# Expert weights by DMA per block, 20 early blocks, and a new order of power and store on GpSimd

**Profiler page.** One profiled execution on the slowest core, in us unless ns is written; L12 is line 12 of the kernel. 1 busy time (PEld: TensorE's weight loads), 2 busy tenths in 40 slices (PEclk: granted clock), 3 DMA queues, 4 the chain that ended last, 5 costly groups with the idle time before them and its releaser, 6 DMA issues.

```text
span 620.5 us, 12357 instructions
## 1 busy us (share of the span) xinstructions
PE 559.8 (90%) x3285; PEld 260.4 (42%) x3286; DVE 434.0 (70%) x1005; ACT 413.5 (67%) x919; POOL 209.5 (34%) x356
## 2 busy tenths in 40 slices
PE   3598999999999999999989999999997769999980
PEld 1122333343343333334324433433334659887770
DVE  4689888888888888889778898887714624443341
ACT  2018778777867877786677677677793837776730
POOL 9203003033230603423151333305123165555552
PEclk8559999999999999999999999999998979999976
DMA  4702511610441261054117204609002511111100
GB/s 140 173 1 93 132 36 53 164 42 20 137 87 35 87 153 38 20 139 84 37 50 163 63 14 131 98 1 324 3 1 74 156 45 50 41 41 39 45 25 1
DMA packets 44168, 47.11 MB, mean 76 GB/s; under 512 B 11453, under 2 KB 35393, under 8 KB 44114
## 3 DMA queue, kind: packets, MB, share of 16 engines
q1 hardware_dynamic: 40210, 41.88, 26.2%
q0 software_dynamic: 2272, 4.24, 2.0%
q10 hardware_dynamic: 1632, 0.39, 0.3%
HBM read 30.28 MB, written 16.27 MB: 75 GB/s over the span
## 4 chain that ended last, share of the span: by engine, by line
PE 65%; DVE 10%; POOL 10%; issue 6%; DMA 3%; SPq 3%; ACT 1%; POOLq 0%; DVEq 0%
PE st_bank L548 19%; PE pv_bank L554 19%; PE s_bank L538 17%; POOL out_dram L1400 6%; DVE maxima L892 4%; POOL out_rstd L1411 3%; PE misc L502 2%; PE misc L567 2%; DVE probs L1218 2%; DVE out_stats L1224 1%; DMA q_stack<-shift_t 1%; DVE out_mean_var L1227 1%; POOL routed_rows L1306 1%; PE misc L586 1%; PE misc L522 1%
## 5 line engine op out<-in xcount | busy, mean ns | idle before, releaser
L892 DVE TENSOR_REDUCE maxima<-s_bank 128x1 f32<-128x512 f32 x512 | 329.5, 682 | 72.8 <-PE s_bank L538 67.6
L769 ACT ACTIVATE probs<-st_bank 128x512 f32<-128x512 f32 x512 | 282.5, 596 | 99.7 <-PE st_bank L548 89.9
L538 PE MATMUL s_bank<-k_stack,q_stack 96*128 96x512 bf16 x512 | 201.6, 396 | 13.9 <-DMA q_stack<-split_parts 10.1
L548 PE MATMUL st_bank<-q_stack,k_stack 128*128 128x512 bf16 x512 | 194.3, 384 | 3.6 <-ACT probs L769 2.3
L554 PE MATMUL pv_bank<-probs,v_stack 128*32 128x512 f32 x1024 | 135.7, 604 | 0.0
L548 PEld LDWEIGHTS st_bank<-q_stack,k_stack 128*128 128x128 bf16 x512 | 49.9, 99 | 145.0 <-ACT probs L769 75.1
L1341 POOL CAST shift<-maxima 128x16 bf16<-128x16 f32 x32 | 6.3, 196 | 229.0 <-DVE maxima L892 229.0
L538 PEld LDWEIGHTS s_bank<-k_stack,q_stack 96*128 96x128 bf16 x512 | 50.3, 99 | 68.8 <-DVE maxima L892 24.9
L864 ACT ACTIVATE probs<-s_bank,probs 128x128 f32<-128x128 f32 x156 | 44.6, 368 | 24.6 <-PE s_bank L697 17.6
L1400 POOL DMA_INDIRECT out_dram<-probs x39 | 40.4, 1035 | 52.9 <-DVE out_var L1229 46.7
L1218 DVE TENSOR_SCALAR probs<-probs,out_mean_var,out_rstd 128x128 f32<-128x128 f32 x39 | 13.5, 346 | 57.8 <-POOL out_rstd L1411 57.8
(11 more groups left out here) (134 smaller groups left out, 509.0 us busy)
## 6 DMA issues: line engine op xcount, KB each, us to landing
k_stack<-split_parts SPq DMA_DIRECT2D x96, 96.0 KB
q_stack<-split_parts SPq DMA_DIRECT2D x96, 96.0 KB
split_parts<-qk_parts SPq DMA_DIRECT2D x24, 256.0 KB, 2.1
routed_rows<-pad_rows SPq DMA_DIRECT2D x8, 325.0 KB
probs<-routed_rows SPq DMA_DIRECT2D x39, 65.0 KB, 1.8
xt_in<-in_x_t_dram SPq DMA_DIRECT2D x8, 256.0 KB, 2.8
x_in<-in_x_dram SPq DMA_DIRECT2D x8, 256.0 KB, 3.3
split_parts<-qk_parts SPq DMA_DIRECT2D x16, 128.0 KB, 2.0
```

The lines of the kernel that those rows point to most:

```text
L538: nc.tensor.matmul(bank[:, :], q_stack[0:ROWS_S, par, h, i * P:(i + 1) * P], k_stack[0:ROWS_S, par, h, :], start=True, stop=True).then_inc ...
L548: nc.tensor.matmul(bank[:, :], k_stack[:, par, h, i * P:(i + 1) * P], q_stack[:, par, h, :], start=True, stop=True).then_inc(st_filled, 1)
L769: nc.scalar.activation(probs[:, n % 2, j, i, :], bank_of(st_bank, j, i)[0][:, :], ACT.Exp, scale=SCALE).then_inc(exp_done, 1)
L892: nc.vector.reduce_max(maxima[:, n % 2, j * TILES + i:j * TILES + i + 1], bank_of(s_bank, j, i)[0][:, :], AXIS_X).then_inc(s_reduced, 1)
```

**Old kernel.**

- time, median of 3 runs: 623.0 us (622.15 to 623.54)
- the profiled execution's own time: 622.22 us
- its span in the profile: 620.5 us
- mean granted TensorE clock: 0.946
- busy over the span: TensorE, VectorE, ScalarE, GpSimd: 90%, 70%, 67%, 34%
- TensorE, windows 515 to 525 and 535 to 545 us: 10.00 of 10 us busy
- TensorE, window 505 to 515 us: 9.09 of 10 us busy, granted clock 0.60
- DMA, windows 475 to 485 and 485 to 495 us: share 0.59 and 0.61

**Task.**

```python
def _L0_ffn_ref(x, gate_w, w1, b1, w2, b2):
    x_flat = x.reshape(-1, D)
    router_probs = jax.nn.softmax(x_flat @ gate_w, axis=-1)
    expert_idx = jnp.argmax(router_probs, axis=-1)
    expert_w = jnp.take_along_axis(router_probs, expert_idx[:, None], axis=1)[:, 0]
    out = jnp.zeros_like(x_flat)
    for e in range(NUM_EXPERTS):
        h = jax.nn.gelu(x_flat @ w1[e] + b1[e], approximate=False)
        y = h @ w2[e] + b2[e]
        sel = expert_idx == e
        out = out + jnp.where(sel, expert_w, 0.0)[:, None] * y
    return out.reshape(Bb, Ss, D)
x = L0_attn_x
x = _layernorm(x + _L0_attn_ref(x, L0_attn_w_qkv, L0_attn_b_qkv, L0_attn_w_o, L0_attn_b_o), axis=-1)
x = _layernorm(x + _L0_ffn_ref(x, L0_ffn_gate_w, L0_ffn_w1, L0_ffn_b1, L0_ffn_w2, L0_ffn_b2), axis=-1)
```

**Modification.** Each block's first weights come by a DMA of its own from HBM into one of 8 buffers, instead of one load of all experts and a copy on ScalarE for each block. Gelu reads its bias from the table of all experts, at an offset from a register, so the bias copy goes too. The row buffers move to the memory of `v_stack`. The early blocks become 20 instead of 8, and are spread over the filling places anew; the DMA queue waits for fewer products of the attention before the first load. On GpSimd a step now first takes block k's power and then stores block k-1.

```diff
-        w1_all = q_stack[:, 0, :, :].rearrange("p h l -> p (h l)").bitcast(F32).rearrange(
-            "p (e f) -> p e f", e=EXPERTS)
+        NX = 8
+        w1_now = q_stack[:, 0, :, :].rearrange("p h l -> p (h l)").bitcast(F32).rearrange(
+            "p (a f) -> p a f", a=NX)
...
+        block_rows = v_stack[:, 0].rearrange("p t h w -> p (t h w)")[:, 0:NX * ROW].rearrange(
+            "p (a r) -> p a r", a=NX)
...
-        EARLY = NX
+        EARLY = 20
...
-        FILLING = {"proj": (0, 1), "x1T": (2,), "logits": (3,), "counts": (4, 5, 6)}
-
-        PADDING = [0, 0, 0, 2, 4, 5, 6, 7, EXPERTS]
+        FILLING = {"proj": (0, 1, 2), "x1T": (3, 4), "logits": (5, 6, 7), "counts": tuple(range(8, EARLY_STEPS))}
+
+        PADDING = [0, 0, 0, 2, 4, 5, 6, 7] + [EXPERTS] * (EARLY + 1 - 8)
...
-                sp.dma_start(w1_all, w1.rearrange("e d f -> d e f")).then_inc(experts_loaded, 16)
...
-                sp.wait_ge(pv_done, BATCHES * GROUPS)
+                sp.wait_ge(pv_done, (BATCHES - 1) * GROUPS)
...
                     sp.dma_start(block_rows[:, buf], scratch[bass.ds(row, P), :]).then_inc(rows_loaded[buf], 16)
+                    e = sp.value_load(expert_of[0:1, k:k + 1] if isinstance(k, int) else expert_of[0:1, bass.ds(k, 1)],
+                                      min_val=0, max_val=EXPERTS - 1)
+                    sp.dma_start(w1_now[:, buf], w1[bass.ds(e, 1)].rearrange("a d f -> (a d) f")
+                                 ).then_inc(w1_loaded[buf], 16)
...
                         pe.wait_ge(turn_copied, k + 1)
-                        pe.wait_ge(w1_copied, k + 1)
+                        pe.wait_ge(w1_loaded[buf], (turn + 1) * 16)
...
-                                                  w1_now[:, par, c * P:(c + 1) * P], block_t[:, par, :],
+                                                  w1_now[:, buf, c * P:(c + 1) * P], block_t[:, par, :],
...
-                def copy_w1(k, par):
-
-                    e = act.value_load(expert_of[0:1, k:k + 1] if isinstance(k, int)
-                                       else expert_of[0:1, bass.ds(k, 1)], min_val=0, max_val=EXPERTS - 1)
-                    if not (isinstance(k, int) and k < 2):
-                        act.wait_ge(gelu_done, k - 1)
-                    nc.scalar.activation(b1_now[:, par, :], b1_t[:, bass.ds(e, 1), :].rearrange("p a c -> p (a c)"),
-                                         ACT.Copy).then_inc(b1_copied, 1)
-                    nc.scalar.activation(w1_now[:, par, :], w1_all[:, bass.ds(e, 1), :].rearrange("p a f -> p (a f)"),
-                                         ACT.Copy).then_inc(w1_copied, 1)
...
-                        act.wait_ge(b1_copied, k + 1)
+                        e = act.value_load(expert_of[0:1, k:k + 1] if isinstance(k, int)
+                                           else expert_of[0:1, bass.ds(k, 1)], min_val=0, max_val=EXPERTS - 1)
...
-                                ACT.Gelu, bias=b1_now[:, par, c:c + 1])
+                                ACT.Gelu, bias=b1_t[:, bass.ds(e, 1), c])
...
                     par = m % 2
+                    if block_at(i, m, 0):
+                        k, _, _ = block_at(i, m, 0)
+                        pool.wait_ge(z_var, k + 1)
+                        if not (isinstance(k, int) and k < 2):
+                            pool.wait_ge(out_ready, k - 1)
+                        stand_apart(pool)
+                        nc.gpsimd.tensor_tensor(out_rstd[:, par:par + 1], out_var[:, par:par + 1], minus_half[:, 0:1],
+                                                ALU.pow).then_inc(z_rstd, 1)
                     if block_at(i, m, 1):
                         k, buf, _ = block_at(i, m, 1)
                         pool.wait_ge(out_ready, k + 1)
...
-                    if block_at(i, m, 0):
-                        k, _, _ = block_at(i, m, 0)
-                        pool.wait_ge(z_var, k + 1)
-                        if not (isinstance(k, int) and k < 2):
-                            pool.wait_ge(out_ready, k - 1)
-                        stand_apart(pool)
-                        nc.gpsimd.tensor_tensor(out_rstd[:, par:par + 1], out_var[:, par:par + 1], minus_half[:, 0:1],
-                                                ALU.pow).then_inc(z_rstd, 1)
```

More of the change, by code:

```diff
@@ L213, in build @@
         probs_flat = probs[:, :, :, :, :].rearrange("p a g t l -> p (a g t l)")
-        NX = 8
-        widths = {"block_rows": NX * ROW, "block_t": 2 * P, "w1_now": 2 * FF, "hidden_t": 2 * FF,
-                  "b1_now": 2 * FCH, "z_now": 2 * D, "out_rows": 2 * D}
+        block_rows = v_stack[:, 0].rearrange("p t h w -> p (t h w)")[:, 0:NX * ROW].rearrange(
+            "p (a r) -> p a r", a=NX)
+        widths = {"block_t": 2 * P, "hidden_t": 2 * FF, "z_now": 2 * D, "out_rows": 2 * D}
         starts, begin = {}, 0
@@ L223, in over_probs @@
             return probs_flat[:, starts[name]:starts[name] + widths[name]].rearrange("p (a x) -> p a x", a=count)
-        block_rows, block_t = over_probs("block_rows", NX), over_probs("block_t", 2)
-        w1_now, b1_now, hidden_t = over_probs("w1_now", 2), over_probs("b1_now", 2), over_probs("hidden_t", 2)
+        block_t, hidden_t = over_probs("block_t", 2), over_probs("hidden_t", 2)
         z_now, out_rows = over_probs("z_now", 2), over_probs("out_rows", 2)
@@ L237, in build @@
         turn_copied = sem("turn_copied")
-        w1_copied = sem("w1_copied")
-        b1_copied = sem("b1_copied")
+        w1_loaded = [sem(f"w1_loaded{i}") for i in range(NX)]
         hidden_filled = sem("hidden_filled")
@@ L664, in step @@
                         if isinstance(k, int) and k == 0:
-                            pe.wait_ge(experts_loaded, 4 * 16)
+                            pe.wait_ge(experts_loaded, 3 * 16)
                         e = pe.value_load(expert_of[0:1, k:k + 1] if isinstance(k, int)
@@ L689, in step @@
                     if block_at(i, m, 0):
-                        k, buf, _ = block_at(i, m, 0)
+                        k, buf, turn = block_at(i, m, 0)
                         par = m % 2
                         pe.wait_ge(turn_copied, k + 1)
-                        pe.wait_ge(w1_copied, k + 1)
+                        pe.wait_ge(w1_loaded[buf], (turn + 1) * 16)
                         if not (isinstance(k, int) and k < 2):
@@ L850, in step @@
                     if isinstance(i, int) and i * NX + m == 0:
-                        copy_w1(0, 0)
                         copy_turned(0, 0)
                     if block_at(i, m, -1):
-                        k, _, _ = block_at(i, m, -1)
-                        copy_w1(k, 1 - par)
-                        copy_turned(k, 1 - par)
+                        copy_turned(block_at(i, m, -1)[0], 1 - par)
                     if block_at(i, m, 0):
                         k, _, _ = block_at(i, m, 0)
-                        act.wait_ge(b1_copied, k + 1)
+                        e = act.value_load(expert_of[0:1, k:k + 1] if isinstance(k, int)
+                                           else expert_of[0:1, bass.ds(k, 1)], min_val=0, max_val=EXPERTS - 1)
                         act.wait_ge(hidden_filled, k + 1)
@@ L875, in tail @@
                             act.wait_ge(plan_step, EARLY_PLAN)
-                            act.wait_ge(experts_loaded, 4 * 16)
+                            act.wait_ge(experts_loaded, 3 * 16)
                         for k in FILLING.get(kind, ()):
```

**Outcome.** The edit saved 2.4% of the run time.

| | before | after |
|---|---|---|
| time, median | 622.75 us (622.15 to 623.54) | 607.79 us (606.73 to 609.22) |
| ratio, 95% interval | | 0.976 (0.9736 to 0.9785) |
| profiled execution's own time, its span | 622.22, 620.5 us | 608.25, 606.4 us |
| busy: TensorE, VectorE, ScalarE, GpSimd | 90%, 70%, 67%, 34% | 91%, 72%, 64%, 35% |

The change saves 15 us. The forecast was 602 us, with a range of 592 to 614.

The account below looks back on a forecast made before the run. GpSimd's chain was taken to bound the expert phase: from about 504 us, 35 stores at 2.55 (89 us) plus 8.5 us give a span near 601.5, with 1.7 us over it 603; 602 us was taken as likeliest, range 592 to 614.

Parts of the forecast that it names:

- its sum: Expert phase: start at about 504 us, 35 stores at 2.55 (89 us), then 8.5 us to the end, span near 601.5.
- The new pace: Expert phase after the reorder: TensorE's 2.51 us and GpSimd's bound meet, 2.55 us a block expected instead of 2.98.
- the bound of 2.5: GpSimd's own work per block: power 0.57, store 1.03 and at most 0.88 between them, 2.5 us in all.
- up to 0.88: GpSimd, between power and store: at most the 0.88 us seen before from the scaling's end to the store's start.
- The step that was off: Start of the sum: GpSimd has taken powers up to block 5, with about 35 stores left at about 504 us.
- 89 forecast: Expert phase from about 504 us to the last store's start: about 35 stores at 2.55 us, 89 us.
- 35 periods of 2.55: Stores left on GpSimd at about 504 us, about 35, each taking 2.55 us.
- 8.5 forecast: End of the kernel: the same 8.5 us as before from the last store's start to the end.
- two loads of 1.1 us a block: DMA-issuing queue: row loads follow by 1.13 us, so two loads a block cost 2.3 us, still under 2.5.
- eight weight loads among the paddings: DMA-issuing queue, early blocks: they put block 8's rows at about 502 us, not much earlier than before.
- a partial cover for the scatter's 5 us: GpSimd's scatter of about 5 us would be partly hidden behind the 20 early blocks.
- ScalarE's relief: ScalarE loses its weight copies, which do not set the pace; worth nothing by itself.

**Why the forecast held, and where its sum was off.**

**The main cause: GpSimd's order.** Before, GpSimd stored block k-1 and then took block k's power. The scaling waited for that power, and the next store for the scaling, so power, scaling, the 0.88 us from the scaling's end to the store's start, and the store stood in one ring of 2.98 us a block. With the power first the store drops out of the ring. Put alone into the kernel before, this order took it from 623.8 to 607.6 us; taken out of the changed kernel, it put the time back to 624.2 us, with stores 2.98 us apart. In both settings it is worth about 16 us, and the whole change 15.

**The new pace was foreseen in size, but in the changed kernel something else sets it.** The forecast said that TensorE's 2.51 us a block would take over, and counted 2.55. With the new order alone, and with the new order and the 20 early blocks, this is so: TensorE is busy 10.00 of 10 us from 525 to 575 us and its blocks follow by 2.50. With the weights by DMA it is not: the chain of waits from 516 to 598 us goes from one output store's landing to the next, 5.2 us for two blocks in its first part against TensorE's 5.0, and from block 15 to 38 the pace is 2.64. The forecast's sum has no such ring; that its 2.55 lies so near is partly luck. GpSimd's own work turned out smaller than the bound of 2.5: two stores came 2.0 us apart behind the scatter, and a store starts 0.26 us after the power, not up to 0.88, since the scaling that it waits for is long done.

**The step that was off is where the fast stretch begins.** The forecast let the sum start at about 504 us with block 5's power taken on GpSimd, and the store of block 4 next. That power came at 507.60 us and that store at 508.42. From there to the last store's start it was 89.6 us, against 89 forecast. Here two errors cancel: the forecast counted 35 periods of 2.55, and there are 34, of 2.64 in the mean, with GpSimd's scatter of the last sequence's rows in them (the gap from block 4's store to block 5's is 7.6 us, and the next stores caught up). From the last store's start to the end of the span it was 8.4 us (8.5 forecast). The 4.4 us at the start are nearly the whole miss of the span, 606.4 against 601.5. Block 8's rows were issued when forecast, at 502.9 us. But the blocks before it ran late: the chain of waits follows the issuing queue to block 4's row load at 488.3 us, whose rows landed 3.1 us later, and then TensorE. TensorE had waited for rows, and its granted clock was 0.67 between 485 and 495 us, where it was 1.00 in the kernel before.

**What the forecast did not price: the weights by DMA.** It held that two loads of 1.1 us a block stay under TensorE's 2.5, and that eight weight loads among the paddings bring block 8's rows at about 502 us, not much earlier than before. Both came true (2.2 us a block; 502.9 us, against 504.0 before). But without these loads the 20 early blocks, which need no row of the last sequence, do not wait for the scatter and are loaded much earlier: with the weights still copied by ScalarE, and the order and the 20 early blocks as in the change, the kernel took 598.8 us, 9 us less than the changed one. Two prices are in this:

- Early, eight weight issues stand between the row loads and the paddings in one queue. Block 8's transpose came 32.0 us after the first row load, against 24.1 with copied weights, and its rows were issued 29.1 us after that load, against 20.4: eight issues of 1.1 us. With the weight loads cut to a sixteenth of their bytes it was still 31.9, so the issues cost these 8 us, not the bytes. The clock may be a part of how they cost them: between 485 and 495 us TensorE's granted clock was 1.00 with copied weights, 0.67 with whole weight loads and 0.62 with cut ones. How much of the 8 us is the clock was not parted.
- Later, the bytes do. The output rows have two buffers, so the scaling of block k waits for the store of block k-2 to land. In the chain of waits of the changed kernel it takes 2.2 to 3.8 us from the start of such a store to its landing, and with scaling, statistics and power this makes the ring of 4.4 to 5.9 us for two blocks, in the mean a little longer than TensorE's two. So from block 15 to 38 the pace was 2.64 us, against 2.50 both with copies and with the cut loads, 3 us in all. With the cut loads this is one profiled execution, the fastest of four; the medians, 607.8 and 605.5 us, differ by 2.3.

The two prices make 11 us, and the spans of the two profiled executions differ by 9.4: the first row load of the kernel with copied weights came 1.5 us later (475.2 against 473.7 us), and why is open.

The Trainium skill, "DMA: Bandwidth & Descriptors", section "Queues, rings and completion order", says that each DMA engine takes turns between the queues it has work for, a packet at a time. The traces fit it, without showing the turns themselves: the stores are issued by GpSimd and the weights by another queue, and the scaling's waits for stores to land fell from 21.8 to 9.1 us in 55 us when fifteen sixteenths of the weights' bytes went. The same page of the Trainium skill, section "Issuing engines are not separate DMA queues", says that starting DMAs from several engines saves only the time on the sequencer, "which is usually small relative to the DMA itself". Here it was not small: one weight load kept the queue for 1.1 us, with the reading of its address, against 2.7 us from its issue to its landing, and of the loss 8 us come from the issues and 3 from the bytes. Issuing the weights from another engine was not tried.

**The 20 early blocks paid for the weight loads.** The forecast took them as a partial cover for the scatter's 5 us. With 8 early blocks instead of 20 the changed kernel took 618.6 us, 10.8 us more. What they fill is more than the scatter: paddings, scatter and landing left TensorE idle for 10.6 us, and the three blocks behind the gap took 4.7 to 4.9 us each instead of 2.5, at the lower of its two clock levels (granted 0.50, 1.2 GHz), and the fourth 3.3. With copied weights the early blocks gave 8.8 us, from 607.6 to 598.8.

So the saving of 15 us is the order's 16, plus about 9 to 11 from the early blocks, less about 9 to 11 for the weights by DMA (9.0 with 20 early blocks, 607.8 against 598.8 us, and 11.0 with 8, 618.6 against 607.6). The forecast had the first. It gave neither of the other two its price, and they nearly cancel, which is luck. ScalarE's relief, which much of the diff is about, is worth nothing, as forecast: with the copies in place the pace is 2.50 us, that of TensorE.

**What to carry to other kernels.**

When an engine both feeds a ring (the power) and drains it (the store), look at which of the two it does first: the work that somebody waits for goes ahead of the work that nobody waits for yet. Moving data from an engine that has time to spare to a DMA queue is not free: count the issues in the stretch where that queue is the one all wait for, and look for transfers with few buffers (here the output rows) that the new bytes will delay. A gap on TensorE can cost more than its length: here the granted clock behind one was 0.50, and the blocks took nearly twice their time.

**What the runs showed of the hardware.**

An indirect store on GpSimd started 0.88 us after the end of the scaling that it waited for, but 0.26 us after the end of the power ahead of it when its wait was already met. Behind an idle stretch of 10.6 us TensorE's eight products of 128 columns took 2.05 and 1.91 us in the two blocks that followed, at a granted clock of 0.50, against 1.06 at 1.00. A load whose address comes from a register cost its queue 1.1 us with the reading of that register's value, whether it moved 65 KB, 256 KB or 16 KB. A store of 128x128 f32 (64 KB) by GpSimd took 2.2 to 3.8 us from its start to its landing beside a 256 KB load every 2.5 us, in the chain of waits of the changed kernel.
